# Graph row passes without POOL's stop at every twelfth gather

**Profile.** How to read it: one execution, slowest core, us unless ns; L and a number is a source line. 1 busy time by engine, 2 the same in 40 slices (tenths; PEclk the granted TensorE clock), 3 DMA queues, 4 the chain that set the end, 5 groups by cost and what they waited for, 6 DMA issues and landing times. The chain is left out here.

```text
span 6118.2 us, 71073 instructions
## 1 busy us (share of the span) xinstructions
PE 4342.7 (71%) x20074; PEld 3493.9 (57%) x20074; DVE 2685.9 (44%) x6863; ACT 1559.9 (25%) x3344; POOL 3280.3 (54%) x3327
## 2 busy tenths in 40 slices
PE   2524566768999698868888799974456666666498
PEld 2413455656787476756667699943344444444387
DVE  7712343433223211135555322264566666666444
ACT  1001232223333233323333443333000000002243
POOL 5776676656565466555555011124666666662555
PEclk8756777888999899989999899977677777777699
DMA  7821223444555455556666117005444444443254
GB/s 257 273 66 54 57 74 96 143 165 150 164 166 167 154 179 175 173 178 197 198 201 202 70 47 216 0 22 166 128 117 116 120 117 119 121 117 117 93 94 88
DMA packets 525313, 819.81 MB, mean 134 GB/s; under 512 B 92251, under 2 KB 433620, under 8 KB 521212
## 3 DMA queue, kind: packets, MB, share of 16 engines
q0 software_dynamic: 153664, 350.84, 20.9%
q1 hardware_dynamic: 277299, 344.30, 17.4%
q10 hardware_dynamic: 94056, 121.41, 5.9%
HBM read 657.52 MB, written 200.73 MB: 140 GB/s over the span
## 5 line engine op out<-in xcount | busy, mean ns | idle before, releaser
L557 POOL DMA_INDIRECT acc<-table,ids x1200 | 1172.9, 977 | 773.0 <-issue 340.1
L1121 PE MATMUL s_part<-both_halves,s_ring 128*128 128x512 f32 x3899 | 1066.6, 427 | 341.8 <-issue 271.6
L1121 PEld LDWEIGHTS s_part<-both_halves,s_ring 128*128 128x128 f32 x3899 | 792.2, 206 | 557.5 <-issue 338.3
L1996 POOL DMA_INDIRECT at_rows<-h_t,ids x832 | 813.5, 978 | 471.0 <-issue 250.7
L1103 PE MATMUL s_part<-acc 128*128 128x257 f32 x3200 | 836.1, 408 | 306.6 <-DMA acc<-xn_d,ids 136.8
L1103 PEld LDWEIGHTS s_part<-acc 128*128 128x128 f32 x3200 | 638.3, 205 | 433.6 <-DMA acc<-xn_d,ids 145.6
L2401 PE MATMUL at_part<-at_rows,at_onehot 128*128 128x264 f32 x1664 | 608.9, 496 | 4.0 <-DVE at_onehot L2218 4.0
L660 ACT ACTIVATE s_ring<-acc 128x896 fp32r<-128x896 bf16 x557 | 493.8, 939 | 375.6 <-issue 150.7
L695 ACT ACTIVATE acc<-s_part 128x257 f32<-128x257 f32 (+1 forms) x304 | 137.6, 454 | 1715.9 <-remote 648.1
L574 POOL DMA_INDIRECT counted<-acc,s_place x448 | 457.2, 1020 | 202.3 <-issue 136.7
L767 DVE TENSOR_TENSOR acc<-acc 128x256 f32<-128x256 f32 x104 | 44.3, 426 | 1068.7 <-ACT acc L695 507.9
(11 more groups left out here) (424 smaller groups left out, 6709.2 us busy)
## 6 DMA issues: line engine op xcount, KB each, us to landing
acc<-counted SPq DMA_DIRECT2D x728, 224.0 KB
counted<-in_x ACTq DMA_DIRECT2D x26, 1568.0 KB
xs_d<-blank SPq DMA_DIRECT2D x38, 1032.0 KB
table<-acc ACTq DMA_DIRECT2D x209, 128.0 KB
acc<-table,ids POOLq DMA_INDIRECT x1203
both_halves<-table SPq DMA_DIRECT2D x21, 896.0 KB, 12.3
ex_x<-xs_d SPq DMA_DIRECT2D x60, 258.0 KB, 3.1
at_rows<-h_t,ids POOLq DMA_INDIRECT x832
```

Of the source, the lines that this page charges most:

```text
L557: pool.indirect_dma_start(rows[:, j % R, k, 0:D], None, table[0:NP_, :], bass.IndirectOffsetOnAxis(cst["ids"][:, t:t + 1], 0)).then_inc(ro ...
L1121: ins = pe.matmul(part[i % 4][:], chunk(n)[:, b * P:(b + 1) * P].bitcast(F32R), both[:, c * BG + b].bitcast(F32R), start=(c == 0 and b == ...
L1996: pool.indirect_dma_start(rows[:, t % AHEAD, :], None, table, bass.IndirectOffsetOnAxis(cst["ids"][:, t:t + 1], 0)).then_inc(rows_in[t % A ...
```

**Old kernel.**

| what | value |
|---|---|
| measured, median of three | 6102.14 us |
| profiled execution, its own time | 6119.91 us |
| its span | 6118.2 us |
| PE busy | 4342.7 us, 71% |
| DVE / ACT busy | 2685.9 / 1559.9 us |
| POOL busy | 3280.3 us, 54% |
| gathers L557 from table, 1200 | 1172.9 us busy, 773.0 us idle before them |
| gathers L557 from xn_d, 400 | 411.0 us busy, 188.4 us idle before them |

**Computes.**

```python
def _hypergraph_conv(x, hei, W, b, num_nodes, num_edges):
    src, he = hei[0], hei[1]
    xw = x @ W.T
    ...
    edge_feat = b_inv[:, None] * jax.ops.segment_sum(xw[src], he, num_segments=num_edges)
    out = d_inv[:, None] * jax.ops.segment_sum(edge_feat[he], src, num_segments=num_nodes)
    return out + b
...
out = _prelu(_hypergraph_conv(x, hyper_edge_index, W1, b1, N_NODES, N_HYPEREDGES), prelu_a)
out = _hypergraph_conv(out, hyper_edge_index, W2, b2, N_NODES, N_HYPEREDGES)
out = _prelu(out + x, prelu_a)
```

**Modification.** Each pass loses the waits at every twelfth transfer. The waits for a free buffer, the order of the gathers and all other engines' programs stay.

```diff
@@ -61,7 +61,6 @@
 LONG = 17
-BURST = 12
 XT_PARTS = 5
@@ -540,10 +539,6 @@
         @block.gpsimd
         def _(pool):
-            def paced(j):
-
-                return j > (FIRST_G if builds else 0)
-
             def gather(j):
                 if j >= R:
                     wait_for_item(pool, at_g[j - R] if opens_next(j - R) else at_g[j - R + 1])
@@ -551,9 +546,6 @@
                     wait_for_item(pool, at_d[LONG - 1])
                 for k in range(JT):
                     t = (G0 + j) * JT + k
-                    before = j * JT + k - 1
-                    if paced(j) and (before + 1) % BURST == 0:
-                        pool.wait_ge(rows_in[before // JT % R], 16 * JT * (before // JT // R) + 16 * (before % JT + 1))
                     pool.indirect_dma_start(rows[:, j % R, k, 0:D], None, table[0:NP_, :],
                                             bass.IndirectOffsetOnAxis(cst["ids"][:, t:t + 1], 0)
                                             ).then_inc(rows_in[j % R], 16)
```

**Outcome.** Slower: a run takes 3.6% more time than it did.

The change made the kernel slower: 6309.47 us (median of eight runs, 6300.62 to 6332.02) against 6099.9 us (6063.72 to 6112.6), a ratio of 1.0356 with a 95% interval of 1.0331 to 1.0381. The profiled execution took 6304.0 us, its span is 6302.3 us, 184 us more than that of the kernel before.

The account below looks back on a forecast made before the run. The prediction took POOL with its stops as nearly as long as PE, binding in the third pass. Gains of 25 us there, 10 in the fourth and 3 in the first made 6102 - 38 = 6064 us, range 6005 to 6125.

Parts of the forecast that it names:

- What bounds the kernel: In a pass of some 610 us, POOL with its stops is nearly as long as PE; without them it has slack.
- Rows earlier for PE: Passes two to four: what counts is PE's 107.3 us of waiting for rows, nearly all in the third.
- What replaces the stops: Third pass: POOL's 93.5 us of stops could return some 50 us if nothing replaced them; half counted, 25 us.
- The strongest other way: Up to 24 gathers queue beside count loads; PE, ScalarE wait; 8 us more in passes two to four, 6130 us.

**Why the prediction was wrong.**

**The measured cause.** Removing the stops cost 3.6% (6309.5 us against 6099.9 us) because POOL then starts its gathers at full speed, one every 1.25 us, 16 and more in a row instead of 12, and such a run holds PE up: it starts matmuls one by one with idle pieces between them, and the signals of its finished sums reach ScalarE late. With one 0.15 us memset ahead of every gather, which makes it one every 1.38 us, and with no stop at all, the kernel took 6078.9 us where the kernel with stops took 6105.3 us. The full loss had gone, and a little more. With the memset at every fourth gather the ratio to the kernel with stops was 1.023, where without memsets it was 1.036. The removed waits were unneeded for the data, but they were the slack in POOL's rate.

**What bounds the kernel.** The prediction said that POOL with its stops was nearly as long as PE in a pass of some 610 us, and would have slack without them. Of the passes that is the third (617 us) alone; the second and fourth took 656 and 676 us. The sum was right, 392 gathers at 1.25 us make 490 us. POOL's own busy time did not change, and its waits for rows of 248.6 us did vanish. It did get slack, and spent it waiting for PE, 567.1 us instead of 131.0 us.

**Rows earlier for PE.** The prediction took PE's 107.3 us of waiting for rows as what could be gained, and said that nearly all of it lay in the third pass. That was misread: PE waited 26.2 us in the second pass, 46.7 us in the third and 30.3 us in the fourth. It also counted as stops 21.8 us of the third pass that ended with another transfer; with the stops gone 11.9 us of such waits were still there. The wait for rows did fall, to 48.2 us, so this step held.

**What replaces the stops: the step that failed.** The prediction held 50 us of the 93.5 us of stops in the third pass for winnable, counted half, 25 us, and with 10 us in the fourth and 3 us in the first came to a gain of 38 us. It assumed that PE and ScalarE would work at their old pace, and its sum put what a faster POOL does to them at nothing. This term was the loss. PE's idle time at "issue", where it waits for nothing that the profile shows, went from 13.6 us to 116.4 us ahead of the matmuls of gathered rows. Its crawls (three or more idle pieces of 0.15 to 2.7 us close together ahead of matmuls, put down to "issue") went from 60 us to 243 us in passes two to four, and its busy time grew too (29 us in the second pass), at a lower granted clock (0.88 for 0.93). Passes two to four grew by 69, 24 and 65 us where they were to shrink by 0 to 5, 25 and 10 us. Another 28 us were lost by the start of the second pass; from 1000 us on, where the first pass had its stops, its crawls went from 22 us to 77 us.

**The strongest other way.** The prediction named gathers that queue beside the loads of counts, with rows landing late and in bunches, at 8 us a pass and 6130 us in all. Its direction was right, but neither its mechanism nor its size. Rows came earlier, not later, for PE. With the bytes of each gather halved the passes took 728, 644 and 743 us, as with whole rows (725, 641, 741). With half the rows in each gather they were longer still (770, 678, 795). With a fourth buffer in the third pass that pass stayed at 646 us. So it is not bandwidth, nor the number of packets, nor buffers. The upper end of the range, 6125 us, was set by this too small price.

**What was there to see.** The kernel before already showed the effect, eleven crawls of 60 us, most of them ending 2 to 3 us after a run of 12 gathers. In the profile it stood as idle time before PE's matmuls that ended with "issue", small enough to be passed over, and as ScalarE copying finished sums up to 9 us after their last matmul. The prediction read the waits by their totals and didn't look at what the other engines did during a run.

**What stays open.** By which path gathers started at 1.25 us hold up matmuls that wait for nothing is not shown. It acts at PE or on PE's signals: in the eight crawls of the third pass after from 2242 to 2440 us the semaphore event of a finished sum comes 5.4 to 9.2 us after the matmul's end, which the profile models, and ScalarE's copy starts within 0.03 us of the event. Two candidates can be narrowed by the trace. During one crawl (2409 to 2415.5 us) the DMA engines were idle most of the time and moved the gathers' queue alone:

```profile
DMA packets 192, 0.52 MB, mean 81 GB/s; under 512 B 64, under 2 KB 64, under 8 KB 192
...
q0 software_dynamic: 192, 0.52, 26.5%
issues: line engine op xcount, KB each, median us to landing
acc<-table,ids POOLq DMA_INDIRECT x3
```

In these eight crawls it is the same, but for 13 packets of SP's queue in one. So the DMA engines were not full. The Trainium skill (DMA: Bandwidth & Descriptors, Queues, rings and completion order) states that a DMA engine takes its queues in turn, a packet at a time; gather packets could slow the other queues so, but neither halved bytes nor halved rows helped. Nor was a fetch of instructions moving data in these crawls, as no packet of an instruction queue is in them; the Trainium skill (Runtime: NRT & Kernel Launch, Instruction fetch mechanics) states that instructions come in blocks of 16 KiB by DMA, ahead of use, and in the stretch from 2230 to 2450 us the trace has six such packets of 16 KB for eight crawls, none of them during a crawl.

**What to carry to other kernels.**

A wait that the data doesn't need may still be what keeps an engine's rate down for the others. Before taking it out, look in the timeline at what the other engines do during the longest unbroken run of that engine, and if they slow down there, price the removal by how much longer such runs become. Here a 0.15 us instruction ahead of each gather did the work of the stops, and the kernel took 0.6% less time than with the stops (ratio 0.9939, interval 0.9913 to 0.9965).

**What the runs showed of the hardware.**

- Gathers of POOL (indirect DMA, 128 rows of 1 KB) started every 1.25 us, 16 and more in a row, hold up PE. Some 15 to 18 us into such a run it starts matmuls 0.7 to 1.4 us apart, until 1 to 3 us after the last gather. The semaphore event of a finished sum comes 5.4 to 9.2 us after the matmul's modelled end, and ScalarE starts 0.02 to 0.03 us after it. At 1.38 us the effect is nearly gone (crawls of 70 us for 243 us in three passes). This is a steep change for a tenth of the rate.
- It does not depend on the bytes (512 B rows for 1 KB rows: 248 us of crawls for 243 us), nor is it cured by fewer rows in a gather. With 64 rows for 128 and a gather every 1.20 us the crawls were 166 us, but PE waited 189.4 us for 70.2 us for chunks that ScalarE widens, and the passes were longer (770, 678 and 795 us for 725, 641 and 741).
- Halving the rows of a gather saves POOL almost nothing: 0.90 us for 0.95 us each. The Trainium skill (DMA: Bandwidth & Descriptors, SWDGE vs HWDGE vs iDMA) states that GpSimd computes a pair of descriptors, one to read and one to write, for each DMA operation and appends them to rings that lie in SBUF. By these two numbers most of a gather's time on POOL is not in proportion to its rows.
